# Fused attention and BitNet feed-forward on 8 cores: own tokens normalised last and quantised in place, weight sums moved

## The edit

- The tiles of the first stage are taken in the order 8 to 31, then 0 to 7. The own tiles come last, and their eight buffers (two are new, at 76 and 84 KB) are kept. Quantisation reads them there; the second load of the own tiles (8 blocks of 1 MB) is gone. It takes them in the order 5, 4, 0, 1, 2, 3, 6, 7, and begins one weight block n earlier.
- NU goes from 18 to 28, NV from 80 to 77, NS from 36 to 26. Four of the ACT sums now run inside the first stage, ten more between the own tiles in the second stage, and the rest behind them; they have 9 buffers in place of 3.
- Blocks gate 0, gate 1 and up 0 are summed by DVE from the buffers in which the gate/up stage wants them; each is loaded once, not twice.

```diff
-NU, NV, NS = 18, 80, 36
+NU, NV, NS = 28, 77, 26
+KEPT = (0, 1, FH)
-S_AFTER = (5, 11, 17, 23, 29)
+S_AFTER = ((6, 13, 20, 28), (8, 17, 26))
-OWN_AT = [1 + 3 * it // 2 for it in range(8)]
+TILE = [(i + 8) % NKC for i in range(NKC)]
+OWN_ORDER = (5, 4, 0, 1, 2, 3, 6, 7)
+OWN_AT = [3 * k // 2 for k in range(8)]
+E_AT = (13, 15, 17, 19)
+U_SLOT = [0, 1, 2, 3, 4, 5, 4, 5, 6, 4, 7, 5, 8, 6]
+while len(U_SLOT) < NU:
+    U_SLOT.append(U_SLOT[-5])
+U_WITH_OWN = {1: (4,), 2: (5, 6), 3: (7,), 4: (8, 9), 5: (10,), 6: (11, 12), 7: (13,)}
...
+        def load_sum(u):
+            slot = U_SLOT[u]
+            if slot in U_SLOT[:u]:
+                e.wait_ge(p_u, max(q for q in range(u) if U_SLOT[q] == slot) + 1)
+            elif slot in (4, 5):
+                e.wait_ge(dkv_mm, NDKV)
+            elif slot >= 6:
+                e.wait_ge(xqn_s, slot - 2)
...
+        for i in range(XR, NKC):
+            e.wait_ge(xn_s, i - XR + 1)
+            if i >= 30:
+                e.wait_ge(dkv_mm, dkv_done(4, KVCD - 1))
+            load_x(i)
+            if i in E_AT:
+                load_sum(E_AT.index(i))
+        load_sum(4)
+        load_sum(5)
+        for k in range(NQT):
+            store_own(k)
+            for u in ((6,), (7, 8), (9, 10), (11,), (12, 13), (14,), (15,), (16,))[k]:
+                load_sum(u)
+        for u in range(17, NU):
             load_sum(u)
...
+            if i in E_AT:
+                abs_early(E_AT.index(i))
...
         dkv_evac(NKC - 6)
+        own_norm(0)
+        dkv_evac(NKC - 5)
+        dkv_evac(NKC - 4)
+        own_int(0)
...
+        for k in range(1, NQT):
+            own_norm(k)
+            own_int(k)
+            for u in U_WITH_OWN[k]:
+                abs_early(u)
+        for u in range(14, NU):
+            abs_early(u)
```

More of the change, by code:

```diff
@@ L61 @@
 LAST_FILL = ITEM_NO["v", HN - 1, 7]
-NU, NV, NS = 18, 80, 36
-NG = 3 * FH - NU - NV - NS
-V_FIRST, S_FIRST, G_FIRST = NU, NU + NV, NU + NV + NS
+NU, NV, NS = 28, 77, 26
+KEPT = (0, 1, FH)
+STREAMED = [k for k in range(3 * FH) if k not in KEPT]
+U_BLOCKS, V_BLOCKS = STREAMED[:NU], STREAMED[NU:NU + NV]
+S_BLOCKS, G_BLOCKS = STREAMED[NU + NV:NU + NV + NS], STREAMED[NU + NV + NS:]
+NG = len(G_BLOCKS)
+assert min(G_BLOCKS) >= 2 * FH
+V_ORDER = list(range(45)) + ["gate0"] + list(range(45, 52)) + ["gate1"] + list(range(52, 72)) + ["up0"]
+V_ORDER += list(range(72, NV))
+NVK = len(V_ORDER)
 V_RING, S_RING = 4, 5
 V_AFTER = (1, 2, 4, 5, 7, 8, 10, 11, 13, 14, 15)
-S_AFTER = (5, 11, 17, 23, 29)
+S_AFTER = ((6, 13, 20, 28), (8, 17, 26))
 XR = 6
@@ L82, in dkv_done @@
     return UNIT_NO[4 * gi + 3, cc] if gi < 2 else NUNIT + 4 * (gi - 2) + cc + 1
-OWN_AT = [1 + 3 * it // 2 for it in range(8)]
+TILE = [(i + 8) % NKC for i in range(NKC)]
+OWN_ORDER = (5, 4, 0, 1, 2, 3, 6, 7)
+OWN_AT = [3 * k // 2 for k in range(8)]
+E_AT = (13, 15, 17, 19)
+NE = len(E_AT)
+U_SLOT = [0, 1, 2, 3, 4, 5, 4, 5, 6, 4, 7, 5, 8, 6]
+while len(U_SLOT) < NU:
+    U_SLOT.append(U_SLOT[-5])
+U_SEM = [slot if slot < NE else slot - NE for slot in U_SLOT]
+U_WITH_OWN = {1: (4,), 2: (5, 6), 3: (7,), 4: (8, 9), 5: (10,), 6: (11, 12), 7: (13,)}
 FILL_AT = {1 + k * 35 // 30: (2 + k // 2, 2 * (k % 2)) for k in range(30)}
@@ L148, in build_nc @@
     otall = at("otall", [128, HN, NQ], BF16, 76)
-    xrs = tuple(at("xr%d" % i, [128, D], F32, kb) for i, kb in enumerate((44, 52, 60, 68, 152, 196)))
+    xrs = tuple(at("xr%d" % i, [128, D], F32, kb) for i, kb in enumerate((44, 52, 60, 68, 152, 196, 76, 84)))
     xnf = at("xnf", [128, 2, FD, 512], BF16, 76)
@@ L155, in build_nc @@
     wring = tuple(at("wring%d" % i, [128, D], BF16, kb) for i, kb in enumerate((180, 184, 188, 192, 40)))
-    xo = at("xo", [128, 2, D], F32, 60)
     xnq = at("xnq", [128, D], F32, 92)
@@ L160, in build_nc @@
     xqf = at("xqf", [128, 2, FD, 128], F16, 196)
-    usum = tuple(at("usum%d" % i, [128, D], F32, kb) for i, kb in enumerate((52, 164, 172)))
+    usum = tuple(at("usum%d" % i, [128, D], F32, kb) for i, kb in enumerate((108, 116, 124, 132, 164, 172, 52, 60, 68)))
     svr = at("svr", [128, V_RING, D], F32, 108)
@@ L218, in build_nc @@
     tp_mm, tp_v, dkv_mm, dkv_s = sem("tp_mm"), sem("tp_v"), sem("dkv_mm"), sem("dkv_s")
-    xo_ld, xqn_s, xqm_v, xq_sc, xqr_s, xq_v = ((sem("xo_ld0"), sem("xo_ld1")), sem("xqn_s"), sem("xqm_v"),
-                                               sem("xq_sc"), sem("xqr_s"), sem("xq_v"))
+    xqn_s, xqm_v, xq_sc, xqr_s, xq_v = sem("xqn_s"), sem("xqm_v"), sem("xq_sc"), sem("xqr_s"), sem("xq_v")
     xt_mm, xt_v, xqs_o = sem("xt_mm"), sem("xt_v"), (sem("xqs_o0"), sem("xqs_o1"))
     qp_mm, qp_ev = sem("qp_mm"), sem("qp_ev")
-    p_in, p_u = tuple(sem("p_in%d" % i) for i in range(3)), sem("p_u")
+    p_in, p_u = tuple(sem("p_in%d" % i) for i in range(5)), sem("p_u")
     v_in, p_v = tuple(sem("v_in%d" % i) for i in range(V_RING)), sem("p_v")
@@ L229, in build_nc @@
     rc_v, nr_v, vo_v, t0_v, qc_v = sem("rc_v"), sem("nr_v"), sem("vo_v"), sem("t0_v"), sem("qc_v")
-    op_mm, ao_v, ao_o = sem("op_mm"), sem("ao_v"), tuple(sem("ao_o%d" % i) for i in range(4))
+    op_mm, ao_v, st_o = sem("op_mm"), sem("ao_v"), tuple(sem("st_o%d" % i) for i in range(4))
     wo_in = tuple(sem("wo_in%d" % i) for i in range(6))
@@ L247, in build_nc @@
     xa_in = (sem("xa_in0"), sem("xa_in1"))
-    y_o, y_l = tuple(sem("y_o%d" % i) for i in range(4)), sem("y_l")
+    y_l = sem("y_l")
     scale_blocks = [w[k] for w in (wg_d, wu_d, wd_d) for k in range(FH)]
@@ L274, in own, with xbuf, xbuf_own @@
         return xqfm[:, 4 * half:4 * half + 4, 8 * k:8 * k + 8, :]
+    def xbuf(i):
+        return xrs[i % XR if i < 30 else i - 24]
+    def xbuf_own(it):
+        return xbuf(TILE.index(it))
     def hqint(n):
@@ L283, in sync_prog, with load_x @@
         e.dma_start(out=identb[:], in_=ident_d).then_inc(c_id, 16)
-        for it in range(XR):
-            e.dma_start(out=xrs[it][:], in_=xk_d[it * 128:(it + 1) * 128, :]).then_inc(x_in[it], 16)
+        def load_x(i):
+            e.dma_start(out=xbuf(i)[:], in_=xk_d[TILE[i] * 128:(TILE[i] + 1) * 128, :]).then_inc(x_in[i % XR], 16)
+        def load_sum(u):
[6 more added lines that the diff above has]
+                e.wait_ge(xqn_s, slot - 2)
+            e.dma_start(out=usum[slot][:], in_=scale_blocks[U_BLOCKS[u]]).then_inc(p_in[U_SEM[u]], 16)
@@ L286, in sync_prog, with store_own @@
+        def store_own(k):
+            e.wait_ge(xt_v, 2 * (k + 1))
+            e.dma_start(out=xqs_d[OWN_ORDER[k]], in_=xqf[:, k % 2, :, :].rearrange("p f c -> p (f c)")
+                        ).then_inc(xqs_o[k % 2], 16)
+        for i in range(XR):
+            load_x(i)
         e.dma_start(out=masksb[:], in_=masks_d).then_inc(c_in, 16)
         e.dma_start(out=cids[0:1, 0:8], in_=cid_d).then_inc(c_in, 16)
-        for it in range(XR, NKC):
-            e.wait_ge(xn_s, it - XR + 1)
-            e.dma_start(out=xrs[it % XR][:], in_=xk_d[it * 128:(it + 1) * 128, :]).then_inc(x_in[it % XR], 16)
@@ L341, in load_up @@
             e.dma_start(out=ust[:, n % 2, :], in_=wu_d[n]).then_inc(uw_in[n % 2], 16)
-        for b in range(NV):
-            if b == NV - 6:
+        for b in V_ORDER:
+            if b == "gate0":
+                e.wait_ge(kv_ev, ITEM_NO["v", 3, 7])
+                load_gate(0)
+            elif b == "gate1":
+                e.wait_ge(kv_ev, ITEM_NO["v", 7, 7])
+                load_gate(1)
+            elif b == "up0":
                 e.wait_ge(kv_ev, ITEM_NO["v", 11, 7])
-                load_gate(0)
                 load_up(0)
[L348 to L351, removed]
+            else:
+                if b >= V_RING:
+                    e.wait_ge(p_v, 2 * V_ORDER.index(b - V_RING) + 2)
+                e.dma_start(out=svr[:, b % V_RING, :], in_=scale_blocks[V_BLOCKS[b]]).then_inc(v_in[b % V_RING], 16)
+        e.wait_ge(p_v, 2 * NVK)
         e.wait_ge(xqs_o[0], 64)
@@ L355, in sync_prog @@
                     ).then_inc(xqf_in, 16)
-        load_gate(1)
         e.wait_ge(kv_ev, LAST_FILL)
@@ L406, in load_y @@
                 for i in range(4):
-                    e.wait_ge(ao_o[i], 64)
+                    e.wait_ge(st_o[i], 64)
             if oc >= 2:
@@ L427, in sync_prog @@
         for s in range(4):
-            e.wait_ge(y_o[s], 64)
+            e.wait_ge(st_o[s], 128)
         e.wait_ge(y_l, 16)
@@ L450, in pool_prog @@
             if n == 10:
-                e.wait_ge(xn_s, NKC)
+                e.wait_ge(xqn_s, OWN_ORDER.index(0) + 1)
                 load_kv_weight(0)
@@ L462, in pool_prog @@
                 e.wait_ge(p_s, i - S_RING + 1)
-            e.dma_start(out=ssr[i % S_RING][:], in_=scale_blocks[S_FIRST + b][:, 1024 * half:1024 * half + 1024]
+            e.dma_start(out=ssr[i % S_RING][:], in_=scale_blocks[S_BLOCKS[b]][:, 1024 * half:1024 * half + 1024]
                         ).then_inc(s_in[i % S_RING], 16)
@@ L468, in pool_prog @@
         for j in range(2):
```

(115 more changed lines are left out.)

## The computation

```python
xn = layernorm(x)                       # x: 2 x 4096 x 2048, f32
q  = xn @ w_dq.T @ w_uq.T               # 16 heads of 128
kv = xn @ w_dkv.T @ w_ukv.T             # k and v out of 512 compressed columns
attn = causal_softmax(q k^T / sqrt(128)) @ v
# feed-forward on the same xn: every activation row and every weight is quantised
act_quant(x):    s = 127 / max|x| of the row;  round(x * s) / s
weight_quant(w): s = mean|w| of the whole matrix; clip(round(w / s), -1, 1) * s
ffn = bitlinear(silu(bitlinear(xn, w_gate)) * bitlinear(xn, w_up), w_down)
out = x + attn @ w_out.T + ffn
```

## Baseline

| | before |
|---|---|
| measured time, median of 3 | 2193.86 us |
| profiled execution, its own time | 2193.48 us |
| span of its slowest core (core 7) | 2191.9 us |
| spans of all cores | 2184.1 to 2191.9 us |
| PE busy | 2137.1 us (97%) |
| DVE busy | 1395.1 us (64%) |
| ACT busy | 1336.9 us (61%) |
| moved by DMA | 571.18 MB |
| HBM read | 547.42 MB |

### Its profile

The page is one execution under the profiler, slowest core; times in us unless marked ns, Lnnn a source line. Parts: engine busy times, 40 slices in busy tenths (PEclk is TensorE's granted clock), DMA queues, the critical chain, the costliest instruction groups (busy, mean ns, idle before and its releaser), DMA issues.

```text
span 2191.9 us, 42910 instructions; the slowest of 8 cores (2184.1 to 2191.9 us)
## 1 busy us (share of the span) xinstructions
PE 2137.1 (97%) x13980; PEld 1141.2 (52%) x13980; DVE 1395.1 (64%) x1967; ACT 1336.9 (61%) x1657; POOL 131.5 (6%) x248
## 2 busy tenths in 40 slices
PE   5999999999999999999999999999999999999998
PEld 5654445677777775444444444444444444444443
DVE  6964525788888878777777777777766544322221
ACT  5863424777777777777777777777624454322220
POOL 0000000000000000000000000000001000000000
PEclk9999999999999999999999999999999999999999
DMA  9976999999999966999999999999759877955551
GB/s 269 296 197 165 229 255 278 274 280 277 283 300 287 289 216 223 310 315 303 305 294 313 305 305 299 311 304 295 239 155 245 281 287 268 317 200 202 199 209 44
DMA packets 93330, 571.18 MB, mean 261 GB/s; under 512 B 10626, under 2 KB 10626, under 8 KB 35266
## 3 DMA queue, kind: packets, MB, share of 16 engines
q1 hardware_dynamic: 59074, 398.81, 53.6%
q0 software_dynamic: 34048, 169.62, 29.8%
HBM read 547.42 MB, written 48.23 MB: 272 GB/s over the span
## 4 chain that ended last, share of the span: by engine, by line
PE 91%; DMA 3%; DVE 2%; issue 1%; ACT 1%; SPq 0%; DVEq 0%; ACTq 0%
PE pp L1330 35%; PE pp L1460 14%; PE pp L1199 8%; PE pp L1294 6%; PE pp L1245 5%; PE pp L1241 5%; PE pp L1396 5%; PE pp L1160 4%; PE pp L1270 3%; DMA hpair<-hs 2%; PE pp L1268 2%; DMA xr<-xk 1%; PE pp L1469 1%; DVE bst L665 1%; PE pp L1272 1%
## 5 line engine op out<-in xcount | busy, mean ns | idle before, releaser
L567 ACT ACTIVATE ptile<-pp 128x512 bf16<-128x512 f32 x576 | 304.4, 562 | 128.0 <-PE pp L1270 56.1
L1330 PE MATMUL pp<-xqfm,tw 128*128 128x512 f16 x1024 | 241.9, 379 | 0.1
L1330 PE MATMUL pp<-tsum,ws 128*128 128x512 f16 x1024 | 241.9, 379 | 0.0
L1330 PE MATMUL pp<-xqfm,ws 128*128 128x512 f16 x1024 | 231.6, 379 | 0.0
L634 ACT ACTIVATE td2i<-dst,thr 128x2048 int16<-128x2048 f32 x48 | 96.1, 2002 | 210.2 <-PE pp L1460 167.3
L1294 PE MATMUL pp<-vg,ptile 128*128 128x129 bf16 x2112 | 214.9, 220 | 3.0 <-issue 2.7
L732 DVE TENSOR_REDUCE accTw<-svr 128x1 f32<-128x1024 f32 x160 | 193.4, 1208 | 0.0
L1294 PEld LDWEIGHTS pp<-vg,ptile 128*128 128x128 bf16 x2112 | 154.0, 98 | 67.4 <-issue 11.0
L1008 DVE TENSOR_SCALAR td<-td2i 128x2048 bf16<-128x2048 int16 x48 | 33.2, 694 | 216.5 <-ACT td2i L634 216.5
L583 ACT ACTIVATE twi<-gst,thr 128x2048 int16<-128x2048 f32 x63 | 126.1, 2002 | 69.7 <-PE pp L1330 68.9
L1460 PE MATMUL pp<-hqa,td 128*128 128x512 bf16 x748 | 163.4, 379 | 1.7 <-DVE hst L1085 1.7
(11 more groups left out here) (182 smaller groups left out, 3477.1 us busy)
## 6 DMA issues: line engine op xcount, KB each, us to landing
gst<-wgt SPq DMA_DIRECT2D x64, 1024.0 KB, 9.3
ust<-wut SPq DMA_DIRECT2D x64, 1024.0 KB, 10.9
dst<-wdt SPq DMA_DIRECT2D x64, 1024.0 KB, 5.4
sgb<-wdt POOLq DMA_DIRECT2D x58, 1024.0 KB, 9.0
svr<-wgt SPq DMA_DIRECT2D x46, 1024.0 KB, 10.8
svr<-wut SPq DMA_DIRECT2D x34, 1024.0 KB, 9.3
xr<-xk SPq DMA_DIRECT2D x32, 1024.0 KB, 9.6
ssr<-wut POOLq DMA_DIRECT2D x60, 512.0 KB, 11.0
```

The lines of the kernel that those rows point to most:

```text
L567: e.activation(out=ptile[:, n % 4, q0:512], in_=banks[3 + n % 3][:, q0:512], func=AF.Exp, scale=SCALE, bias=EXPB).then_inc(ex_s, 1)
L1330: mm = e.matmul(out=banks[bank_no], lhsT=weights[:, fc, :], rhs=tokens[:, :, fc, :], start=(start and fc == 0), stop=(fc == 7), skip_group ...
```

## A guess before measuring

PE was taken to bound the kernel nearly everywhere after the first 60 us. From 2193.9 us, 1 us of gain was taken off and 3 us of second-stage waits added, giving 2196 us, range 2188 to 2208.

## Measured

The kernel now needs 0.57% more time.

| | before | after |
|---|---|---|
| measured time, median of all 6 runs | 2193.95 us | 2207.91 us |
| the same without disturbed runs | 2193.86 us (5 runs) | 2206.36 us (4 runs) |
| after / before, without disturbed runs | | 1.0057, 95% interval 1.0045 to 1.0069 |
| profiled execution, its own time | 2193.48 us | 2205.2 us |
| span of its slowest core | 2191.9 us (core 7) | 2203.5 us (core 3) |

What follows compares the result with a forecast made beforehand.

Steps and rivals of the forecast that it cites:

- the case that was held to be the likeliest: Whole kernel: time within 0.2% of the kernel before, chance 0.42; faster by over 0.2% had 0.22, slower 0.36.
- Removing 11 MB of loads: Own tiles and kept blocks: 8 tiles and 3 blocks fewer to load, at most 1 us of gain.
- the risk: Second stage: ACT stands before a sum whose block was requested late, the next own tile waits behind; 3 us in all.
- the forecast's own sum: Second stage: 19.7 us of steps plus the load must fit in PE's 30.3 us from one own tile to three further.
- three like waits: Second stage: PE waits 1.9 us if a block lands in 12.5 us, none at 7.4 us; this occurs three times.
- The strongest way to a slower kernel: Second stage: loads beside projection weights take 15 us, PE waits 4 to 5 us three times, time 2207 us.
- The four sums in the first stage: 60 to 120 us: about 2 us more ACT work on every second tile, counted as 0 to 1 us.
- the ring of tiles covers the loads: First stage: the ring of tiles was said to cover the loads, the reason for counting only 0 to 1 us.
- The gain: Whole kernel: at most 1 us, as the change takes nothing off PE and the end does not wait for DMA traffic.
- as free of them as the forecast said: Attention: ACT is busy for 524.94 of 680 us and PE does not wait for it, so moving ten sums frees nothing.

## Afterwards

### Why the prediction was right about the main place and wrong about the size

The main cause of the slowdown is the order of ACT's instructions in the query stage. ACT stands before the sum of a weight block that was requested only after an earlier own tile had been stored, and the next own tile, ready since long, stands behind it. On core 3 the block took 18.7 us to land, ACT idled 10.7 us, PE idled 9.8 us and then needed 2.75 us more for its next work, at a granted clock of 0.50. The query stage grew from 175.9 to 186.8 us in the median of the cores; with the same sums placed one own tile later it took 175.6 us. A second, separate loss of 5.0 us in the first stage came with four more blocks loaded there, and attention gave 2.9 us back.

- The time was forecast at 2196 us, as no change that counts, in a range of 2188 to 2208. It is 2206.4 us (2207.9 over all six runs), 0.57% slower (0.45 to 0.69%): within the range, near its edge, and not the case that was held to be the likeliest.
- Removing 11 MB of loads was said to give 1 us at most. Nothing here contradicts it: from the first gate product on, the kernel takes 1344.8 us before and 1345.1 us after, and of the stages before it only attention is shorter. No run removed these loads alone.
- The mechanism that was named as the risk, ACT held up before a sum whose block is still on its way, is the one that acted. What was mis-sized is the term for it: 3 us where 10.9 were measured. It took the landing time of a block as 12.5 us, the median of three loads of the kernel before. The median after is 12.8 us on core 3, so the median was right, but the one load that mattered took 18.7 us, with a second block of sums, the first key and value weights (16.2 us to landing) and projection weights moving beside it. By the forecast's own sum (19.7 us of other steps and the load, against 30.3 us of work that PE has meanwhile), 19.7 + 18.7 - 30.3 is 8.1 us of wait where 9.8 were measured, and the lower clock behind it was left out. It was also counted as three like waits of 0 to 1.9 us; there was one long one, on all eight cores, and a short one ahead of it on two.
- The strongest way to a slower kernel, put at 2207 us with waits of 4 to 5 us three times, had the total right by luck. It put all of it into the query stage, at some 13 us; measured were 10.9 us there, 5.0 in the first stage and 2.9 the other way in attention.
- The four sums in the first stage were priced at 0 to 1 us, by ACT's work, "as the ring of tiles covers the loads", and stood in the sum with nothing. That step failed. The first stage lost 5.0 us. Its DMA share was already 0.91 on core 3 from 60 to 120 us; with four more megabytes it was 1.00, tiles landed in 15.4 instead of 7.7 us, and the ring of tiles ran dry between 120 and 150 us, from some 17 us after the last early sum was added up, with projection weights loaded beside the tiles by then. The tile that PE waited for is also one whose load the change holds back; how much that added is open. With the early sums cut to 8 columns and the held loads kept, the first stage took 176.3 us.
- The gain was put at 1 us at most; attention gave 2.9 us. From 380 to 1100 us, PE waited 5.4, 5.8 and 8.0 us in total on cores 0, 3 and 7 before, nearly all of it with no cause that the profile names, and 2.8, 2.0 and 1.4 us after. Leaving ten ACT sums out of attention in the kernel before moved it from 491.1 to 490.0 us, which is within the spread of the cores; whether PE was as free of them as the forecast said stays open.

The Trainium skill, TensorE: Matmul & The Clock Gate, "Architectural detail: the array is 16× 32×32, not 1× 128×128", calls ACT's and DVE's queues strict FIFO. The trace agrees: ACT idled 10.7 us ahead of the sum while the normalisation behind it had its data.

### What to carry to other kernels

Work that fills a gap on an in-order engine must have its data there before the gap opens: place it by the slowest load of the stretch, not by the median, and put it one round later when in doubt. A filler that waits holds up what stands behind it, even when all of that is ready. Extra loads in a stage that already uses more than 0.9 of the DMA engines are paid with the slack of its ring of buffers, and the bill can come late: here the loads were asked for between 55 and 78 us, and PE waited at 146 us.

### What the runs showed of the hardware

- In the profiled execution of the changed kernel with its sums one own tile later, cores 4 and 5 had a granted clock of 0.81 from 80 to 230 us, which is neither of the two levels, while PE was busy throughout; cores 6 and 7 of the same die had 0.98 and 1.00 over the same stretch. Two windows of 20 us of it on core 4 stand below (length, busy time of PE, PE weight loads, DVE, ACT and POOL with their numbers of instructions, granted clock, DMA share, GB/s). 16 products of the first stage took 4.37 instead of 3.62 us, the first query projection began at 195 us, where the six other cores have 184 in the median, and the core ended at 2215.1 us.

```profile
80.00:100.00 20.00, 20.00 (x118) 10.31 (x117) 17.57 (x33) 18.86 (x30) 0.00 (x0) 0.81 1.01 335
...
200.00:220.00 20.00, 20.00 (x90) 8.91 (x89) 6.99 (x11) 4.10 (x2) 1.06 (x2) 0.81 0.56 113
```

- A wait can leave the path while the loads behind it get slower: with the sums one own tile later the blocks landed in 24.3 us (core 0) instead of 10.2, and the query stage was 11 us shorter.
